# A routing table filled by two engines, and the last 42 rows of a product split in a chunk of 106

### Which function is being tuned?

```python
capacity = int(math.ceil(N / E) * CAP_FACTOR)     # N = 4096 tokens, E = 8 experts: 512
tok_order = jnp.argsort(-R, axis=0)
topC = tok_order[:C, :]
keep = jnp.zeros((N, E), dtype=bool).at[topC, jnp.arange(E)[None, :]].set(True)
```

```python
HID = int(DIM * 4 * 2 / 3)                        # 682 = 5 * 128 + 42
h = h @ w1 + b1
a, g = jnp.split(h, 2, axis=-1)
h = a * jax.nn.gelu(g, approximate=False)
x = x + h @ w2 + b2
```

### Which lines change?

In the routing phase GpSimd no longer clears all of `LH`. It clears a row of 16 numbers, and ScalarE copies that row into the unused columns of `LH` in eight pieces, one for each expert; TensorE waits for them ahead of the product of the tables. The search makes 14 rounds and not 15.

In the layers the low part of the last 42 rows of the inner layer is put under the high part, in partitions 64 to 105 of the same tile, with 22 rows of zeros between; the high part of the last 42 rows of `w2` is copied to the same partitions, and the rows below its low part are zero. The last chunk is then two matmuls of 106 rows, and not three of 42. GpSimd clears the chunk's tile once for each sequence of each turn, ahead of the bias sum, and ScalarE waits for that before it writes the high part there.

```diff
-        ITER = 15
+        ITER = 14
+        GAP = R.sb("gap", [LO - HI])
+        gap_zero, gaps = R.sem("gap_zero"), R.sem("gaps_filled")
...
-                nc.gpsimd.memset(LH[:], 0.0).then_inc(const, 1)
+                nc.gpsimd.memset(GAP[:], 0.0).then_inc(gap_zero, 1)
...
-                v.wait_ge(const, 9)
+                v.wait_ge(const, 8)
...
+                pe.wait_ge(gaps, E_)
                 for e in range(E_):
                     pe.wait_ge(hot, e + 1)
...
+            @block.scalar
+            def _(act):
+                act.wait_ge(gap_zero, 1)
+                for e in range(E_):
+                    nc.scalar.activation(LH[:, e].rearrange("p c (k n) -> p (c k) n", n=LO)[:, :, HI:LO],
+                                         GAP[:].unsqueeze(1).broadcast_to([P, 3 * COLS, LO - HI]), ACT.Copy).then_inc(gaps, 1)
...
         def hidden(s, m, low=False):
 
+            if low and m == MH - 1:
+                return HH[s][P // 2:, m, :]
...
                     sp.wait_ge(*ring.used(t0, ("w2", STREAMS - 1, NT // 2 - 1)))
+                    sp.wait_ge(mset, 5)
...
-                for x in (mask, shift, carry):
-                    nc.gpsimd.memset(x[:], 0.0).then_inc(mset, 1)
-                pool.wait_ge(mset, 3)
+                for x in (mask[:], shift[:], carry[:], plain(W2[0][:, MH - 1, :]), plain(W2[1][:, MH - 1, :])):
+                    nc.gpsimd.memset(x, 0.0).then_inc(mset, 1)
+                pool.wait_ge(mset, 5)
...
+                    hold(pool, K.pool_passed, *w2_split.now(l))
+                    nc.gpsimd.tensor_copy(W2[0][P // 2:WIDE, MH - 1, :], W2[2][0:TAIL, MH - 1, :]).then_inc(*w2_split.up())
...
-                            pool.wait_ge(*ring.moved(t, ("wo", s, NT // 2 - 1)))
+                            hold(pool, K.pool_passed, *ring.moved(t, ("wo", s, NT // 2 - 1)))
+                            nc.gpsimd.memset(plain(HH[s][:, MH - 1, :]), 0.0).then_inc(*cleared.up())
...
                             act.wait_ge(*ring.moved(t, ("a", s, m)))
+                            if m == MH - 1:
+                                act.wait_ge(*cleared.at(t, s + 1))
...
-                                for m in range(MH):
-                                    r = P if m < MH - 1 else TAIL
-                                    mm = split_matmul(nc, bank[:, i % 2 * D:(i % 2 + 1) * D],
-                                                      (HH[s][0:r, m, i * P:(i + 1) * P], hidden(s, m, True)[0:r, i * P:(i + 1) * P]),
-                                                      [x[0:r, m, :] for x in W2[0:2]], start=(m == 0), stop=(m == MH - 1))
+                                out, block = bank[:, i % 2 * D:(i % 2 + 1) * D], slice(i * P, (i + 1) * P)
+                                for m in range(MH - 1):
+                                    split_matmul(nc, out, (HH[s][:, m, block], hidden(s, m, True)[:, block]),
+                                                 [x[:, m, :] for x in W2[0:2]], start=(m == 0), stop=False)
+                                nc.tensor.matmul(out, HH[s][0:WIDE, MH - 1, block], W2[0][0:WIDE, MH - 1, :], start=False, stop=False)
+                                mm = nc.tensor.matmul(out, HH[s][0:WIDE, MH - 1, block], W2[1][0:WIDE, MH - 1, :], start=False, stop=True)
```

More of the change, by code:

```diff
@@ L1487, in layer_phase @@
         weights = (("wqkv", Wqkv), ("wo", Wo), ("w1", W1))
-        w_high, w_split, w2_split = (Sig(R.sem(n), c) for n, c in (("weights_high", 3), ("weights_split", 3), ("w2_split", 4)))
+        w_high, w_split, w2_split = (Sig(R.sem(n), c) for n, c in (("weights_high", 3), ("weights_split", 3), ("w2_split", 5)))
         tabs = Sig(R.sem("scaled_tables"), 4)
@@ L1515, in layer_phase @@
         yb2 = Sig(R.sem("bias_added"), STREAMS)
+        cleared = Sig(R.sem("rest_cleared"), STREAMS)
         fin = Sig(R.sem("out_ready"), STREAMS)
@@ L1636, in _ @@
                         for s in two:
-                            pool.wait_ge(*ring.moved(t, ("wo", s, NT // 2 - 1)))
+                            hold(pool, K.pool_passed, *ring.moved(t, ("wo", s, NT // 2 - 1)))
+                            nc.gpsimd.memset(plain(HH[s][:, MH - 1, :]), 0.0).then_inc(*cleared.up())
                             nc.gpsimd.tensor_tensor(O[s][:, :, D:2 * D], Y[s][:], b2[:].unsqueeze(1).broadcast_to([P, NT, D]), ALU.add).then_inc(*yb2.up())
                         rstd_of(1)
-                        for x in (pstep, k_ready, roped, shares, yb2, rs):
+                        for x in (cleared, pstep, k_ready, roped, shares, yb2, rs):
                             x.close()
@@ L2116, in _ @@
                         turn_normed(1)
-                        pe.wait_ge(*w2_split.at(l, 4))
+                        pe.wait_ge(*w2_split.at(l, 5))
                         times_w2(0, 0)
```

### What does the profiler show before the change?

One profiled execution on the slowest core, in us unless ns is written; L12 is line 12 of the kernel. 1 busy time (PEld: TensorE's weight loads), 2 busy tenths in 40 slices (PEclk: granted clock), 3 DMA queues, 4 the chain that ended last, 5 costly groups with the idle time before them and its releaser, 6 DMA issues.

```text
span 2153.3 us, 34411 instructions
## 1 busy us (share of the span) xinstructions
PE 1676.8 (78%) x10469; PEld 1336.2 (62%) x10469; DVE 1345.7 (62%) x3638; ACT 848.5 (39%) x2276; POOL 810.5 (38%) x655
## 2 busy tenths in 40 slices
PE   7686321467584889998988988979898899889888
PEld 3485321444363668766867766866776687667667
DVE  7387477611375865775685487468548757755854
ACT  3353000021112663482373266347326634723732
POOL 5177140066323740551262064136207404511630
PEclk9675555578796999999999999989999999989999
DMA  5443410054335000000100100220010001001001
GB/s 157 125 138 105 149 40 0 3 150 67 62 124 180 21 11 23 28 21 20 41 21 11 51 21 11 77 66 21 11 51 21 11 11 41 21 20 41 21 11 49
DMA packets 108289, 110.55 MB, mean 51 GB/s; under 512 B 16668, under 2 KB 103440, under 8 KB 108080
## 3 DMA queue, kind: packets, MB, share of 16 engines
q1 hardware_dynamic: 66544, 65.78, 10.2%
q10 hardware_dynamic: 35392, 33.71, 4.7%
q0 software_dynamic: 6144, 8.52, 2.4%
HBM read 68.92 MB, written 39.08 MB: 50 GB/s over the span
## 4 chain that ended last, share of the span: by engine, by line
PE 49%; DVE 10%; issue 5%; ACT 4%; DMA 0%; DVEq 0%; ACTq 0%; POOL 0%; POOLq 0%; SPq 0%; PEldq 0%
PE layer_bank L124 12%; PE layer_bank L125 11%; PE layer_bank L126 11%; PE layer_bank L2100 4%; PE layer_bank L2087 4%; PE layer_bank L2073 4%; ACT layer_scores L1924 3%; PE layer_bank L1997 2%; DVE layer_o L1746 1%; DVE layer_o L1747 1%; PE layer_bank L2015 1%; DVE layer_probsT_r L1804 1%; PE layer_bank L1981 1%; DVE layer_ss L1708 1%; DVE layer_along_t L1675 1%
## 5 line engine op out<-in xcount | busy, mean ns | idle before, releaser
L1610 POOL TENSOR_TENSOR layer_along_t<-layer_along_t,layer_scores 128x1024 f32<-128x1024 f32 x64 | 173.9, 2717 | 372.4 <-DVE layer_scores L1677 367.2
L1924 ACT ACTIVATE layer_scores<-layer_scores,layer_nmax 128x256 f32<-128x256 f32 (+1 forms) x512 | 240.1, 475 | 63.1 <-DVE layer_nmax L1773 63.1
L1773 DVE CUSTOM_DVE_ANT_0 layer_scores<-layer_bank,layer_mask 128x256 f32<-128x256 f32 (+1 forms) x512 | 169.7, 387 | 48.9 <-PE layer_bank L2073 43.5
L124 PE MATMUL layer_bank<-layer_wqkv_high,layer_hT 128*128 128x512 f32 x384 | 160.4, 418 | 32.9 <-DVE layer_wqkv_low_r L1662 23.3
L2087 PE MATMUL layer_bank<-keep_ident,layer_scores 128*128 128x128 f32 x896 | 133.6, 289 | 54.3 <-DVE layer_o L1747 24.6
L1953 ACT ACTIVATE layer_scores<-layer_bank,layer_b_g 128x512 f32<-128x512 f32 x96 | 65.9, 687 | 262.0 <-PE layer_bank L126 262.0
L2087 PEld LDWEIGHTS layer_bank<-keep_ident,layer_scores 128*128 128x128 f32 x896 | 99.8, 145 | 97.5 <-issue 35.0
L125 PE MATMUL layer_bank<-layer_wqkv_low_r,layer_hT 128*128 128x512 f32 x384 | 155.1, 404 | 0.0
L126 PE MATMUL layer_bank<-layer_wqkv_high,layer_oT 128*128 128x512 f32 x384 | 154.5, 402 | 0.0
L124 PE MATMUL layer_bank<-layer_hT,layer_w_high 128*128 128x512 f32 (+1 forms) x352 | 141.1, 401 | 16.1 <-DVE layer_oT L1761 16.1
L1629 POOL TENSOR_TENSOR layer_scores<-layer_scores,layer_rden 128x256 f32<-128x256 f32 (+1 forms) x128 | 103.1, 826 | 133.4 <-DVE layer_rden L1720 133.4
(11 more groups left out here) (319 smaller groups left out, 4367.4 us busy)
## 6 DMA issues: line engine op xcount, KB each, us to landing
layer_y<-y SPq DMA_DIRECT2D x18, 512.0 KB, 3.8
mlstm_m<-running_max SPq DMA_DIRECT2D x16, 512.0 KB, 6.6
layer_along_t<-x SPq DMA_DIRECT2D x16, 512.0 KB, 4.4
y<-layer_o ACTq DMA_DIRECT2D x16, 512.0 KB, 3.3
out<-layer_along_t ACTq DMA_DIRECT2D x16, 512.0 KB, 4.1
expert_rows<-router_row ACTq DMA_DIRECT2D x8, 528.0 KB, 4.6
first_ctx<-ctx SPq DMA_DIRECT2D x8, 512.0 KB, 8.7
nrm_x<-x SPq DMA_DIRECT2D x8, 512.0 KB, 9.0
```

Of the source, the lines that this page charges most:

```text
L124: nc.tensor.matmul(out, wh, dh, start=start, stop=False)
L1610: nc.gpsimd.tensor_tensor(T1[i][:], T1[i][:], T2[i], ALU.add).then_inc(*roped.up())
L1773: ins = nc.vector.tensor_tensor_reduce(SM[k % RB][:, c, own, :], psum[:, own, :], mask[:, own, :], -1.0, 3.0e38, ALU.add, ALU.min, nmax[k ...
L1924: ins = nc.scalar.activation(x, x, ACT.Exp, bias=nmax[k % RB][:, c:c + 1], scale=-1.0, accum_out=den[k % RB][:, c:c + 1])
```

### How fast was the old version?

| | |
|---|---|
| median of 3 runs | 2152.03 us (2149.36 to 2160.6) |
| profiled execution | 2155.03 us, span 2153.3 us |
| TensorE busy | 1676.8 us, 78%, 10469 matmuls |
| VectorE busy | 1345.7 us, 62% |
| ScalarE busy | 848.5 us, 39% |
| GpSimd busy | 810.5 us, 38% |
| mean granted TensorE clock | 0.866 |

### What happened to the run time?

The kernel now needs 2.6% less time.

The kernel takes 2097.32 us (median of 4 runs, 2095.83 to 2101.66) against 2153.16 us before: the ratio is 0.9739, with a 95% interval of 0.9717 to 0.976. That is 55.8 us less; 2101 us (2086 to 2120) had been forecast.

What follows compares the result with a forecast made beforehand. The prediction took VectorE to bound the routing search and TensorE the layers' second product, both serial there. Its terms summed as 2152 - 18.7 - 4.0 - 30 + 2 = 2101 us, range 2086 to 2120.

Steps and rivals of the forecast that it cites:

- Without the big fill the first round is like the others: Routing search: without GpSimd's big table fill, the first round should be like the others, -18.7 us.
- One round less: Routing search: making one round less should save 4.0 us.
- ScalarE's eight copies of zeros into the table run beside the search: Routing: ScalarE's eight pieces run beside the search and should end long before the table is used.
- The gaps at the change of rows go: Layers' second product: with 106 rows the gaps go, 0.47 us less per block, -30 us; if they stayed, -7.7 us.
- Costs of 2 us on the path: 16 GpSimd fills of about 0.5 us, mostly in its waits, two more copies and a longer start: +2 us.

### Why was the prediction right?

The kernel went from 2153.2 to 2097.3 us, 55.8 us less, where 2101 us had been forecast. The main cause is in the second product of the layers: there the changes between matmuls of 128 and of 42 rows cost 0.37 us in each of 64 blocks of 128 tokens (at TensorE's 2.4 GHz), and they are gone with a tail of 106 rows. With the new tail but its two matmuls on 42 rows the kernel took 2118.2 us, 20.9 us more, with as many matmuls. The second cause, nearly as large, is one VectorE copy that GpSimd's fill of the table had held up for 19.36 us. With the fill kept, and the copy and the scaling beside it written with two inputs, the kernel before fell from 2154.7 to 2135.6 us. The forecast came out 4 us too high: the layers gave 35 to 37 us where 30 had been counted, and the 2 us added for costs do not show.

- *Without the big fill the first round is like the others, 18.7 us less.* Right. From the first small copy to the second it was 22.68 us before and is 3.98 us after. The profile of before told it by the copy's two ends: it began behind the fill's start, ended where the fill ended, and a copy of the same eight numbers took 0.16 us in the next round. The kernel before with two-input forms beside the same fill shows that the form of VectorE's instruction decided it. The Trainium skill, "SBUF — State Buffer", section "Who interferes with whom", states that copies and scalings of VectorE in a two-port mode and GpSimd's instructions lock each other out for a whole instruction, and that an instruction of two SBUF inputs contends only with a GpSimd instruction that reads SBUF. The traces agree, at 19.36 us for the copy and 0.16 us for the product beside a fill that reads nothing.
- *One round less, 4.0 us.* Right: the rounds are 3.95 us apart, and with the stall gone but 15 rounds the stretch from the search to the one-hot table took 73.6 us, with 14 rounds 69.8. Together the two terms are 22.7 us, and that stretch shrank by 22.6, from 92.4 to 69.8 us.
- *ScalarE's eight copies of zeros into the table run beside the search.* Right. They took 11.09 us and had ended 58 us before the one-hot columns began.
- *The gaps at the change of rows go, 0.47 us for each of 64 blocks, 30 us.* Right in mechanism and size for a block: it went from 2.51 to 2.03 us. Of those 0.48 us, 0.11 is the matmul left out (with a third matmul of 106 rows the block took 2.14 us, the kernel 2107.8 us) and 0.37 the changes of rows. The evidence of before was thin: that 106 rows would go like 128 was expected, because both need most of the array's rows, and no row of before showed it; the runs confirm the outcome and not that reason. The Trainium skill, "TensorEngine Tiling (Array Packing)", section "Key Properties", states that a change of the tiling mode drains TensorE, and its section "Available Configurations" lists modes of 128, 64 and 32 rows. The traces fit that, as 42 rows among 128 cost time (0.37 us a block) and 106 rows do not; they do not show which mode a matmul of 42 or of 106 rows ran in.
- *Costs of 2 us on the path, for GpSimd's new fills, two more copies and a longer start.* None of it shows, though no run had these costs alone. The 16 fills of 0.525 us lie ahead of a wait of GpSimd for VectorE's statistics, which is 47.6 us in all after the change (52.0 before); no other engine's wait in the profile ends on them or on the bias sums behind them, which take 2.41 us where they took 2.37.

With the routing put back as before the kernel took 2117.9 us, so the layers alone took 36.8 us off; their stretch of the trace shrank by 35 us. That is 4 to 6 us more than 64 x 0.48 = 30.7. The turns do not gain alike: from the sum behind the second sequence's attention to the same sum of the next turn the first two gained 3.2 and 3.4 us (27.6 and 31.0 us ahead of the kernel before, where they had been 24.4 and 27.6), the third 6.4 us (37.4 us ahead). In the third turn the clock differs. These are two windows: a stretch of that turn in the kernel before, and under it the same kind of stretch of the kernel after (start:end, length, then the busy us of TensorE, its weight loads, VectorE, ScalarE and GpSimd, the granted clock, the DMA share and GB/s):

```profile
1190.00:1200.00 10.00, 10.00 (x41) 8.62 (x40) 2.96 (x5) 1.27 (x2) 0.00 (x0) 0.55 0.01 2
```

```profile
1159.00:1168.00 9.00, 9.00 (x50) 8.30 (x49) 3.73 (x6) 1.95 (x3) 0.00 (x0) 0.81 0.01 2
```

TensorE was busy throughout in both, but mostly at 1.2 GHz in the first (0.55) and mostly at 2.4 GHz in the second (0.81). At 1.2 GHz a change of rows costs more. These are TensorE's rows from the first stretch, and under them from the second:

```profile
1191.66 0.41 PE L126 MATMUL layer_bank<-layer_w_high,layer_probsT_r 128*128 128x256 f32 x1
1192.00 0.58 PE L124 MATMUL layer_bank<-layer_w_high,layer_qkT_r 42*128 42x256 f32 x1
1192.38 0.41 PE L125 MATMUL layer_bank<-layer_w_low_r,layer_qkT_r 42*128 42x256 f32 x1
1192.60 0.41 PE L126 MATMUL layer_bank<-layer_w_high,layer_probsT_r 42*128 42x256 f32 x1
1192.94 0.58 PE L124 MATMUL layer_bank<-layer_w_high,layer_qkT_r 128*128 128x256 f32 x1
1193.32 0.41 PE L125 MATMUL layer_bank<-layer_w_low_r,layer_qkT_r 128*128 128x256 f32 x1
...
1196.82 0.41 PE L125 MATMUL layer_bank<-layer_w_low_r,layer_qkT_r 42*128 42x256 f32 x1
```

```profile
1160.58 0.42 PE L126 MATMUL layer_bank<-layer_w_high,layer_probsT_r 128*128 128x256 f32 x1
1160.80 0.42 PE L2066 MATMUL layer_bank<-layer_w_high,layer_qkT_r 106*128 106x256 f32 x1
1161.01 0.41 PE L2067 MATMUL layer_bank<-layer_w_low_r,layer_qkT_r 106*128 106x256 f32 x1
1161.23 0.41 PE L124 MATMUL layer_bank<-layer_w_high,layer_qkT_r 128*128 128x256 f32 x1
```

With 106 rows every start is 0.21 or 0.22 us behind the one before it; with 42 rows the two starts behind a change come 0.34 and 0.38 us behind theirs. Such a block of before takes 4.44 us, and by these rows some 0.8 us of it (an estimate: 0.59 for the changes and 0.21 for the matmul left out) is saved, not 0.48. Two profiles of each form of the layers bear this out. TensorE's busy time in the second product was 176.2 us in the kernel before and 177.6 with the two-input forms, which has the same layers; it was 142.4 us in the kernel after and 143.8 with the routing put back. Both pairs differ by 33.8 us, 3 us more than 30.7. Of its blocks' time 31.1 and 31.8 us lay at 1.2 GHz with the old layers, 16.0 and 19.1 us with the new.

So part of the surplus is time at the lower clock. Which turn has it differs between executions: counted from sum to sum as above, the second and third turn took 179.9 and 182.4 us in the kernel before, but 183.3 and 178.6 with the two-input forms. Nor does it follow the change of rows alone, as the blocks had 25.5 us at 1.2 GHz with three matmuls of 106 rows and 17.1 us with two of 42. What sets it stays open, and so does the rest of the surplus; 4 to 6 us is within the width of the measurement's interval (0.9717 to 0.976, some 9 us).

### What carries over to other kernels?

Look for a small instruction that takes a hundred times as long as its twin in the next round, and see what long instruction of another engine ends where it ends: taking the long one away, or writing the small one in a form with two inputs, took the same 18.7 us out of the first round here (22.68 to 3.98 us). In a chain of matmuls of 128 rows, look at the starts around a tail of fewer rows: its changes can cost as much as its own matmuls. Padding 42 rows to 106, with useful work in the padding, took 0.48 us off a block of 2.51 us, though it left out only 0.11 us of matmul. Only 42 and 106 rows were run; at which number of rows the cost begins is not shown.

### What did the runs show of the hardware?

- A change between 128 and 42 rows delays two starts, not one: at 2.4 GHz 0.21 to 0.22 us in place of 0.12 for the first matmul behind the change and again for the next, on the way in and on the way out (0.37 us for both ways); at 1.2 GHz 0.34 and 0.38 us in place of 0.21 (0.59 us for both ways).
- Zeros in a tail of 106 rows cost no time: its starts are 0.12 us apart at 2.4 GHz, as between two matmuls of 128 rows or two of 42.
- GpSimd's fill of 24,576 bf16 numbers a partition took 20.57 us whether VectorE's copy waited for it or two-input products ran beside it.
